# Who forms the low part of K and Q: one ScalarE read and one VectorE read of PSUM, or two ScalarE reads and a GpSimd subtraction in SBUF

## What was changed

ScalarE reads the bank of a K or Q unit twice: once to the high part, once to a full-precision tile `kq` in SBUF, and frees the bank. GpSimd subtracts the high part from `kq` and so forms the low part; there is one `kq` tile, and the second read waits until GpSimd is done with the last one. VectorE has no part in it. The scores wait for the count of finished low parts. `bias_f`, `ones` and `pick` lose their own SBUF tiles: `bias_f` and `ones` borrow `kq` late in the program. In the head, VectorE's statistics of the second chunk come right after V3.

```diff
+HEAD_KQ = [u for u, name in enumerate(HEAD_START) if name[0] in "KQ"]
...
-        bias_f = sb("bias_f", [P, D], F32)
...
+        kq = sb("kq", [P, D], F32)
...
+        def kq_parts(kind, i, half):
+
+            if kind == "Q":
+                return queries_hi[:, i, :], queries_lo[:, i, :]
+            cols = slice(half * CHUNK, (half + 1) * CHUNK)
+            return keys_hi[:, i, cols], keys_lo[:, i, cols]
+
+        bias_f = kq
...
+                                sp.wait_ge(w_total, 1)
+                                sp.dma_start(bias_f[:, :], bf.partition_broadcast(P)).then_inc(bf_loaded, 16)
...
+            def kq_rest(kind, i, half, k):
+                pool.wait_ge(kq_full, k + 1)
+                hi, lo = kq_parts(kind, i, half)
+                nc.gpsimd.tensor_tensor(lo, kq[:, :], hi.bitcast(F32), ALU.subtract).then_inc(kq_low, 1)
+
             rstd(1)
-            pool.wait_ge(b_loaded, 4 * 16)
+            for k, u in enumerate(HEAD_KQ):
+                kq_rest(HEAD_START[u][0], int(HEAD_START[u][1]), 0, k)
+            pool.wait_ge(b_loaded, 3 * 16)
...
+                    done = unit_in(c, first, last, s - 1)
+                    if done and done[0] in "KQ":
+                        kq_rest(done[0], done[1], 1 - half, kq_before(c, s - 1))
                     if not (first and s == 0):
                         repeat(c * SLOTS + s - 1, (s - 1) % 2)
...
+                    if last and s == 3:
+                        nc.gpsimd.memset(kq[:, 0:P], 1.0).then_inc(ones_made, 1)
...
-            def keep(kind, i, u, half, bank=pj):
+            def keep(kind, i, u, half, k, bank=pj):
 
                 act.wait_ge(unit_done, u + 1)
-                to, bias = ((queries_hi[:, i, :], bias_q) if kind == "Q" else
-                            (keys_hi[:, i, half * CHUNK:(half + 1) * CHUNK], bias_k))
-                nc.scalar.activation(to, bank[:, :], ACT.Identity, bias=bias[:, i:i + 1]).then_inc(kq_high, 1)
+                act.wait_ge(unit_free, u)
+                to, _ = kq_parts(kind, i, half)
+                bias = bias_q if kind == "Q" else bias_k
+                nc.scalar.activation(to, bank[:, :], ACT.Identity, bias=bias[:, i:i + 1])
+                act.wait_ge(kq_low, k)
+                nc.scalar.activation(kq[:, :], bank[:, :], ACT.Identity, bias=bias[:, i:i + 1]).then_inc(kq_full, 1)
+                act.wait_ge(kq_full, k + 1)
+                act.sem_inc(unit_free)
...
-            act.wait_ge(b_loaded, 4 * 16)
-            for u, name in enumerate(HEAD_START):
-                if name[0] in "KQ":
-                    keep(name[0], int(name[1]), u, 0, head_bank[u % 4])
+            act.wait_ge(b_loaded, 3 * 16)
+            for k, u in enumerate(HEAD_KQ):
+                name = HEAD_START[u]
+                keep(name[0], int(name[1]), u, 0, k, head_bank[u % 4])
...
-                        keep(*done, 1 - half)
+                        keep(*done, 1 - half, kq_before(c, s - 1))
...
-            def finish(kind, i, u, half, kq=None, pj=pj):
-
-                if kind in "QK":
-                    dve.wait_ge(kq_high, kq + 1)
-                    if kind == "Q":
-                        hi_t, lo_t, bias = queries_hi[:, i, :], queries_lo[:, i, :], bias_q
-                    else:
-                        cols = slice(half * CHUNK, (half + 1) * CHUNK)
-                        hi_t, lo_t, bias = keys_hi[:, i, cols], keys_lo[:, i, cols], bias_k
-                    nc.vector.scalar_tensor_tensor(out=lo_t, in0=pj[:, :], scalar=bias[:, i:i + 1], in1=hi_t.bitcast(F32),
-                                                   op0=ALU.add, op1=ALU.subtract).then_inc(unit_free, 1)
-                elif kind == "V":
+            def finish(kind, i, u, half, pj=pj):
+
+                if kind == "V":
...
-            for i in range(KT):
-                head_finish("K", i)
-                if i == 2:
-                    dve.wait_ge(x_loaded, 2 * 16)
-                    for j in range(CB):
-                        block_stats(j, 1)
-            head_finish("Q", 0)
-            head_finish("Q", 1)
+            dve.wait_ge(x_loaded, 2 * 16)
+            for j in range(CB):
+                block_stats(j, 1)
...
-                    if done and done[0] in "KQ":
-                        finish(*done, 1 - half, kq_before(c, s - 1))
...
+            pe.wait_ge(kq_low, len(HEAD_KQ))
...
+                pe.wait_ge(kq_low, min(kq_before(c, n % SLOTS - 1), KQ0 + (CHUNKS - 1) * KQ_FULL + 2))
...
+                        pe.wait_ge(ones_made, 1)
+                        nc.tensor.matmul(pj[:, 0:1], kq[:, 0:P], small[:, 0:1], start=True, stop=True).then_inc(w_total, 1)
```

More of the change, by code:

```diff
@@ L149, in preln_block_kernel @@
         epsilon = sb("epsilon", [P, CB], F32)
-        pick = sb("pick", [P, P], F32)
-        ones = sb("ones", [P, P], F32)
         pick_b = sb("pick_b", [P, P], BF16)
@@ L172, in preln_block_kernel @@
         bv_loaded = sem("bv_loaded")
+        bf_loaded = sem("bf_loaded")
         b_loaded = sem("b_loaded")
@@ L181, in preln_block_kernel @@
         w_total = sem("w_total")
+        ones_made = sem("ones_made")
         w_scale = sem("w_scale")
@@ L205, in preln_block_kernel @@
         unit_high = sem("unit_high")
-        kq_high = sem("kq_high")
+        kq_full = sem("kq_full")
+        kq_low = sem("kq_low")
         x_turned = sem("x_turned")
@@ L354, in _ @@
             sp.dma_start(bias_k[:, :], bk).then_inc(b_loaded, 16)
-            for dst, src in ((bias_o, bo), (bias_f, bf)):
-                sp.dma_start(dst[:, :], src.partition_broadcast(P)).then_inc(b_loaded, 16)
+            sp.dma_start(bias_o[:, :], bo.partition_broadcast(P)).then_inc(b_loaded, 16)
             load_res(0, 0)
@@ L460, in _ @@
             made(nc.gpsimd.memset(epsilon[:, :], EPS))
-            made(nc.gpsimd.memset(ones[:, :], 1.0))
-            made(nc.gpsimd.memset(pick[:, :], 0.0))
+            made(nc.gpsimd.memset(pick_b[:, :], 0.0))
             pool.wait_ge(consts, n_const)
-            made(nc.gpsimd.memset(pick[0:1, :], 1.0))
-            made(nc.gpsimd.memset(pick[P // 2:P // 2 + 1, :], 1.0))
-            made(nc.gpsimd.memset(pick[P - DH:P - DH + 1, :], 1.0))
+            made(nc.gpsimd.memset(pick_b[0:1, :], 1.0))
+            made(nc.gpsimd.memset(pick_b[P // 2:P // 2 + 1, :], 1.0))
+            made(nc.gpsimd.memset(pick_b[P - DH:P - DH + 1, :], 1.0))
             pool.wait_ge(consts, n_const)
@@ L480, in _ @@
             made(nc.gpsimd.tensor_copy(ident_b[:, :], ident[:, :]))
-            made(nc.gpsimd.tensor_copy(pick_b[:, :], pick[:, :]))
             assert n_const == N_CONST
@@ L756, in head_finish @@
                     dve.wait_ge(bv_loaded, 16)
-                if kind == "K" and i == 0:
-                    dve.wait_ge(b_loaded, 4 * 16)
                 u = HEAD_START.index("V0 late" if (kind, i) == ("V", 0) else f"{kind}{i}")
-                finish(kind, i, u, 0, sum(name[0] in "KQ" for name in HEAD_START[:u]), head_bank[u % 4])
+                finish(kind, i, u, 0, head_bank[u % 4])
             dve.wait_ge(rstd_done, 1)
@@ L952, in _ @@
             dve.wait_ge(bias_made, 1)
+            dve.wait_ge(bf_loaded, 16)
             nc.vector.tensor_scalar(bias_v[:, :], bias_f[:, :], small[:, 9:10], None, ALU.mult).then_inc(bias_made, 1)
@@ L1136, in step @@
                         pe.wait_ge(w_sums, 1)
-                        nc.tensor.matmul(pj[:, 0:1], ones[:, :], small[:, 0:1], start=True, stop=True).then_inc(w_total, 1)
+                        pe.wait_ge(ones_made, 1)
+                        nc.tensor.matmul(pj[:, 0:1], kq[:, 0:P], small[:, 0:1], start=True, stop=True).then_inc(w_total, 1)
                     if mine:
@@ L1193, in _ @@
                     turn_ints(b + 2)
-N_CONST = 14
+N_CONST = 12
 N_IDENT = 2
```

## The computation

```python
x = x + attention(layernorm(x), wq, bq, wk, bk, wv, bv, wo, bo)
x = x + ffn(layernorm(x), weight, bias)

# attention: q = x @ wq.T + bq, k, v alike; 16 heads of 32
#   scores = q k^T * 32 ** -0.5, only where |i - j| <= 128
#   out = softmax(scores) v, then out @ wo.T + bo
# ffn:
#   w_scale = mean(|weight|);  w = sign(weight) * (|weight| > 0.5 * w_scale)
#   i_scale = max(|x|) / 127;  xq = clip(round(x / i_scale), -128, 127)
#   out = xq @ w.T * w_scale * i_scale + bias
```

## Baseline

| what | value |
|---|---|
| profiled execution, its own time / span | 1670.37 us / 1668.4 us |
| PE busy | 1615.7 us (97%) |
| DVE busy | 1329.6 us (80%) |
| ACT busy | 1086.6 us (65%) |
| POOL busy | 290.2 us (17%) |
| mean granted TensorE clock | 0.991 |
| K/Q high part, L557 ACT, x128 | 0.69 us each |
| K/Q low part, L691 DVE, x128 | 0.72 us each |

### Its profile

How to read it: one execution, slowest core, us unless ns; L and a number is a source line. 1 busy time by engine, 2 the same in 40 slices (tenths; PEclk the granted TensorE clock), 3 DMA queues, 4 the chain that set the end, 5 groups by cost and what they waited for, 6 DMA issues and landing times.

```text
span 1668.4 us, 44998 instructions
## 1 busy us (share of the span) xinstructions
PE 1615.7 (97%) x16440; PEld 1242.8 (74%) x16451; DVE 1329.6 (80%) x4042; ACT 1086.6 (65%) x2945; POOL 290.2 (17%) x476
## 2 busy tenths in 40 slices
PE   7999999999999999999999999999999999987598
PEld 6777787777777788777777778777777777765354
DVE  7688888878788878878787887888788887778587
ACT  3566666666666666666666666666666666666387
POOL 3121121112211111112211111211212111111100
PEclk9999999999999999999999999999999999999799
DMA  5000101010100101010010101011010101011298
GB/s 177 26 28 27 52 15 52 27 51 15 52 27 27 39 28 52 27 39 27 27 52 24 42 27 52 15 38 41 27 52 14 52 27 39 27 39 52 83 376 331
DMA packets 47960, 92.81 MB, mean 56 GB/s; under 512 B 3840, under 2 KB 3840, under 8 KB 47744
## 3 DMA queue, kind: packets, MB, share of 16 engines
q1 hardware_dynamic: 47744, 89.93, 15.7%
HBM read 56.37 MB, written 33.55 MB: 54 GB/s over the span
## 4 chain that ended last, share of the span: by engine, by line
PE 95%; DVE 2%; issue 1%; ACT 1%; DMA 0%; POOL 0%; SPq 0%; POOLq 0%; DVEq 0%; ACTq 0%
PE bank L1080 20%; PE bank L979 15%; PE bank L981 14%; PE bank L980 14%; PE bank L1097 12%; PE bank L1065 11%; PE bank L1180 4%; PE bank L1000 2%; PE bank L1084 2%; PE bank L1170 1%; PE bank L1177 1%; DVE keys_lo L691 1%; ACT probs L595 0%; ACT probs_t L588 0%; DVE probs_t L802 0%
## 5 line engine op out<-in xcount | busy, mean ns | idle before, releaser
L595 ACT ACTIVATE probs<-probs,neg_max 128x384 f32<-128x384 f32 (+1 forms) x1024 | 610.0, 599 | 15.5 <-DVE neg_max L816 14.0
L816 DVE CUSTOM_DVE_ANT_0 probs<-bank,mask 128x384 f32<-128x384 f32 (+1 forms) x1024 | 509.6, 535 | 59.5 <-PE bank L1065 56.5
L588 ACT COPY probs_t<-bank 128x384 f32<-128x384 f32 (+1 forms) x512 | 238.7, 466 | 426.9 <-PE bank L1080 426.4
L1080 PE MATMUL bank<-ident,probs 128*128 128x128 f32 x2944 | 422.9, 278 | 8.1 <-DVE probs_t L802 4.3
L1080 PEld LDWEIGHTS bank<-ident,probs 128*128 128x128 f32 x2944 | 332.9, 141 | 100.9 <-issue 54.5
L802 DVE COPY probs_t<-bank 128x384 f32<-128x384 f32 (+2 forms) x512 | 312.2, 610 | 68.8 <-PE bank L1084 65.7
L514 POOL COPY spread<-inv_sum 128x128 f32<-128x128 f32 x256 | 75.1, 293 | 1152.8 <-DVE inv_sum L806 1138.0
L1097 PE MATMUL bank<-probs_t,v 128*32 128x128 f32 x5888 | 214.1, 277 | 10.8 <-ACT probs_t L588 7.8
L1097 PEld LDWEIGHTS bank<-probs_t,v 128*32 128x32 f32 x5888 | 145.5, 109 | 101.0 <-issue 88.7
L595 ACT ACTIVATION_READ_ACCUMULATOR probs<-probs,neg_max 128x1 f32 x1024 | 194.6, 190 | 0.0
L823 DVE TENSOR_TENSOR att<-bank,probs_t 128x128 f32<-128x128 f32 x256 | 74.4, 290 | 95.9 <-PE bank L1097 89.5
(11 more groups left out here) (119 smaller groups left out, 2592.6 us busy)
## 6 DMA issues: line engine op xcount, KB each, us to landing
x_res<-in_L_attn_x_dram SPq DMA_DIRECT2D x64, 256.0 KB, 2.7
out_dram<-x_res SPq DMA_DIRECT2D x64, 256.0 KB, 2.1
out_dram<-v SPq DMA_DIRECT2D x32, 512.0 KB, 7.3
x_in<-in_L_attn_x_dram SPq DMA_DIRECT2D x15, 1024.0 KB, 5.5
x_early<-out_dram SPq DMA_DIRECT2D x12, 512.0 KB, 6.3
probs<-out_dram SPq DMA_DIRECT2D x12, 512.0 KB, 6.2
x_in<-out_dram SPq DMA_DIRECT2D x8, 512.0 KB, 6.3
x_in<-in_L_attn_x_dram SPq DMA_DIRECT2D x4, 256.0 KB, 3.7
```

The lines of the kernel that those rows point to most:

```text
L588: nc.scalar.copy(probs_t[:, parity, h * WIN + keys[0] * P:h * WIN + keys[1] * P], t_bank[0][:, keys[0] * P:keys[1] * P]).then_inc(out_even, 1)
L595: nc.scalar.activation(probs[:, j, cols], probs[:, j, cols], ACT.Exp, bias=neg_max[:, j:j + 1], scale=-1.0, accum_out=row_sum[:, j:j + 1]) ...
L816: nc.vector.tensor_tensor_reduce(out=probs[:, j, cols], in0=scores[h][:, cols], in1=mask[:, cols], scale=-SCALE, scalar=FAR, op0=ALU.add, ...
L1080: last = nc.tensor.transpose(t_bank[h % 2][:, j * P:(j + 1) * P], probs[:, parity * HG + h, j * P:(j + 1) * P], ident[:, :])
```

## Expected

The prediction took TensorE, busy 97% of the span, to bound the kernel. Its terms, +4.7 +0.7 -3.2 +3 -1.7, summed to +3.5 us, giving 1671.5 us, range 1665.5 to 1675.5.

## Measured

New time over old: 1.0015, so close to no change.

The changed kernel took 1670.37 us (20 runs, 1667.88 to 1671.35), the kernel before 1667.66 us in the same series (20 runs, 1666.04 to 1670.82). The ratio is 1.0015, 95% interval 1.0008 to 1.0021: slower by 2.7 us, a small loss that is clear of noise.

The account below looks back on a forecast made before the run.

Parts of the forecast that it names:

- The head's chain: Head: six low parts follow GpSimd's power, alternate with full reads through one kq, end near 47.7 us; +4.7 us.
- The clock after the pause: After the head's longer pause: up to 1 us of matmuls at the lower clock, +0.7 us in the sum.
- The waits for K and Q at the start of a unit: Unit starts in the slots: TensorE's two waits for low parts, 6.3 and 3.2 us in all, go.
- the 3.2 us put down to the Q units: Slots: what stays of the saving from the two waits that go, -3.2 us in the sum.
- The slot after K3: Slot after K3: GpSimd does power, subtraction, then copy to spread, so the 0.42 us saved is waited for again.
- the 3 us of loss in the three such slots with 256 keys: Shorter slots after K3, with 256 keys: three cases may lose about 1 us each, +3 us in the sum.
- Relief of VectorE, the guess of -1.7 us: Elsewhere in the kernel: VectorE's lighter load was guessed to save time, -1.7 us in the sum.

## Afterwards

### Why the prediction came out right, and which terms of it were wrong

**The main cause.** The change loses in the head what it wins in the slots, and a little more. With the six K and Q units of the head alone put back on VectorE the kernel took 1662.61 us: 7.8 us less than the changed kernel, and 5.1 to 5.5 us less than the kernel before (1667.66 us in one series, 1668.12 us in the other). So the new head costs 7.8 us, the changed slots win about 5 us, and the difference is the measured loss of 2.7 us. The forecast was 3.5 us more than before, 1671.5 us; it came to 1670.37 us.

Both numbers include time at a lower granted clock. The slots by themselves win 4.2 us: so much shorter they are in the traces, and so far apart are runs, at the same mean clock, of the kernel before and of the one with its head put back (1666.29 and 1662.09 us at 0.994). The longer pause of TensorE costs 4.8 us. That makes 0.6 us, and the other 2.1 us of the loss are, as an estimate from these figures, time at the lower clock. In line with that, the three runs of the kernel before whose mean clock was 0.990 took 1670.83 to 1671.35 us, no less than the changed kernel at 0.990 (1670.61 to 1671.23 us).

**The head's chain: right, and well sized.** The prediction said that GpSimd's six low parts would start behind the layer-norm power near 35.7 us, then alternate with the full reads through the one `kq` tile, and end near 47.7 us, 4.7 us late. In the trace the first low part starts at 36.71 us and the last ends at 48.67 us, in an execution in which the whole head was 1.06 us late already, after a stretch at the lower clock near its start; TensorE's pause grew from 1.61 to 6.40 us, by 4.79 us. With the power moved behind the second low part the pause was 3.23 us and the kernel 3.6 us faster than the changed one. So the late start is 3.17 us of it, the longer way of the last unit 1.62 us.

**The clock after the pause: named, but too small.** The prediction put 0.7 us on it, and the timed runs leave about 2.1 us. The two traces sum to +1.10 us, with large terms of both signs: slot 0, the first behind the pause, took 5.89 us at a granted clock of 0.56 after the longer pause, and 5.03 us at 0.68 before the change, but the kernel before had another such stretch in slot 3 (0.76), which the changed one was spared. Three pauses were run. With 6.4 us the mean clock was 0.990 to 0.992 in 40 runs of four kernels; with 3.23 us it was 0.990 to 0.994 in 11 runs; with 1.61 us it was 0.990 to 0.994 in 28 runs of the kernel before, 19 of them at 0.993 or 0.994, and 0.993 or 0.994 in the 5 runs with the head put back. So the long pause makes the high values rare and the short one does not secure them. Putting the head back took 7.8 us off the time and 4.79 us off the pause, so 3.0 us beyond the pause. How much falls in which stretch varies from run to run and stays open.

**The waits for K and Q at the start of a unit: right.** The prediction had TensorE's two waits for low parts go, since ScalarE frees the bank sooner. All 23 waits went, 9.5 us, and the 3.2 us put down to the Q units stay won: the first two slots of sequences 2 to 4 are 0.67 and 0.26 us shorter, and slot 14 of three chunks 0.27 us, 3.6 us in all. Another 0.7 us came from small gains in the first slots of other chunks, which the prediction did not have.

**The slot after K3: right where it said that the saving is lost again, wrong where it said that it costs more.** K3 is the last K unit of a chunk, and its low part is formed in slot 12. TensorE used to wait 0.42 us there for it (0.31 to 0.94 us over the 14 chunks); it now waits 0.50 us for `spread`, a copy of GpSimd's that the transposes need, since GpSimd does the power (1.04 us), the subtraction (1.30 us) and the copy (0.30 us) in that order. Of the 14 slots of this kind 13 changed by +0.01 to +0.05 us in length. But the 3 us of loss in the three such slots with 256 keys were not there: they changed by +0.01, -0.33 and +0.02 us. The step that failed took the old wait there as the usual 0.42 us. In a shorter slot TensorE reaches the unit's start sooner, so the old wait was longer as well (0.59, 0.94 and 0.60 us), and the new one (0.66 us in all three) only replaced it. That this wait is the order on GpSimd and nothing else is shown: with the power put behind the copy, and nothing else moved, the waits for `spread` fell from 7.2 to 0.2 us and the kernel took 1662.73 us, 7.6 us less than the changed one.

**Relief of VectorE, the guess of -1.7 us: wrong.** It is nothing that these runs can measure. With a pass of 0.65 us given back to VectorE in each slot after a K or Q unit, the kernel took 1670.77 us, the changed one's 1670.37 within its noise, and each slot kept its length within 0.03 us but for a few of the first and the last chunk. VectorE had slack in these slots; what counted was when the bank was free.

**Luck in the sum.** Three terms were off: +3 us that were not there, -1.7 us in the place of which the slots won 1.1 us more than their 3.2 us, and the clock, put 1.4 us too low. These errors nearly cancelled, so the sum of +3.5 us came out closer to the measured +2.7 us than its parts were. The mechanism of the head, the largest term, was right and not luck.

### What to carry to other kernels

When work moves to another engine, look for what that engine does just ahead of it in program order at each place: here a 1.3 us subtraction of GpSimd took back the saving only in the slots where it stood behind a power and ahead of a copy that TensorE needs, and putting the power last there was worth 7.6 us. The hand-over through a single buffer was free at the pace of the steady loop, at most one unit in a slot of about 5.9 us, and turned into a serial chain of 2.1 us a unit in the head, where units come back to back and the chain started late. When a spare load is added to test a theory, check in the trace that it leaves the other engines' durations alone; here a spare pass with two inputs cost 4.4 us and one of nearly the same length with one input 0.4 us, within noise.

### What the runs showed of the hardware

VectorE and GpSimd disturb one another, and it depends on what VectorE does. In the slots of the changed kernel a GpSimd subtraction of 128x512 f32 took 1.30 us (median; 1.26 us with VectorE idle). It took 1.30 us beside a VectorE reduction with one SBUF input (0.65 us, starting 0.23 us earlier), and 1.65 us beside a VectorE `scalar_tensor_tensor` with two SBUF inputs (0.72 us, starting 0.23 us earlier). The loss follows the overlap: over 107 such pairs GpSimd took 1.44, 1.65 and 1.82 us where the two overlapped by 0.27, 0.49 and 0.66 us, so the loss is about the overlap less 0.15 us. VectorE's own pass, which started first, stayed at 0.72 us.

The Trainium skill, page "SBUF — State Buffer", section "SBUF: two separate sides", says that a VectorE operation with two SBUF inputs and a GpSimd operation that reads SBUF exclude one another, and that the later one stands still until the first is done. The traces agree, with 1.65 against 1.30 us for two inputs and no change beside the reduction.

One input is not always harmless. In the head of the changed kernel VectorE normalizes x with `tensor_scalar`, one 128x512 f32 input from SBUF and one such output, beside GpSimd's first two subtractions. The four operations took 3.80 us there, against 1.91 us in the kernel before, where GpSimd had nothing to do beside them; single ones took 1.43 and 1.54 us in the place of 0.54, and GpSimd's second subtraction took 1.57 us. The timelines, changed kernel first, then the one before:

```profile
36.85 3.80 DVE L697 TENSOR_SCALAR x_in<-x_in,ln_stat,ln_rstd 128x512 f32<-128x512 f32 x4 [1.70 <-POOL ln_rstd L458]
38.80 1.57 POOL L504 TENSOR_TENSOR keys_lo<-kq,keys_hi 128x512 fp32r<-128x512 f32 x1 [0.80 <-ACT kq L582]
...
42.84 1.91 DVE L670 TENSOR_SCALAR x_in<-x_in,ln_stat,ln_rstd 128x512 f32<-128x512 f32 x4
```

The granted clock fell after the pause of the head in one trace and not in another with the same pause of 1.61 us: slot 0 had 0.68 before the change and 1.00 with the head put back. A stretch at the lower of the two levels shows in the timeline as 512-column matmuls starting 0.43 us apart, where the higher level has 0.23 us.
